# Sixteen of 24 layer-input tiles turned by DMA transposes instead of TensorE

### What does this kernel compute?

```python
h = relu(layernorm(x))                            # x: 16 graphs, 512 nodes, 384 features, f32
q, k, v = h @ Wq + bq, h @ Wk + bk, h @ Wv + bv   # 12 heads of 32
s = where(adj > 0, q @ k.T / sqrt(32) + beta * adj, -9e15)
x = x + softmax(s) @ v
g = relu(layernorm(x))
for wl, bl, ws, bs, wr, br, gain, shift in layers:      # 2 layers
    a = softmax(g @ g.T / sqrt(384)) * adj
    a = a / (a.sum(-1) + 1e-10)
    ctx = upper(a) @ (g @ wl.T + bl) + diag(a) * (g @ ws.T + bs) + lower(a) @ (g @ wr.T + br)
    g = relu(layernorm(ctx) * gain + shift)
x = x + g
```

### What was edited?

`CROSSBAR` lists 16 pieces: the four of `h1` of graph 1, the eight of `xt` of graph 0, and the four of `xt` of graph 1's first layer. For these, ScalarE and VectorE split the tile as it lies (nodes on partitions) into a ring of two buffers `nat`, and SP issues one DMA transpose of the two f16 parts (128 partitions x 768 elements, 192 KB) into `ht`. The other eight tiles go by TensorE as before. `h1_t` is gone: the attention inputs use `ht` too, so a DMA transpose first waits until the products of the input before are done. SP's other transfers get new slots, a new order of issue. The slots of all other engines stay.

```diff
+CROSSBAR = [("h1", 1, t) for t in range(T)] + [("xt", 0, k) for k in range(LAYERS * T)] + [("xt", 1, t) for t in range(T)]
+NAT_RING = 2
...
-put("wl", 0, -119.6, -82.6, -70.5, -68.9, -55.3, 44.4, first=3)
-put("rw", 0, 81.8)
-put("sl", 1, -69.4, -49, 20.4, 31.3, 31.3, 134.2)
-put("pk", 1, -35.3, 20.3, 111.9, 111.9, 174.9, 183)
+put("wl", 0, -119.6, -82.6, -70.5, 22.7, 25.5, 36.6, first=3)
+put("rw", 0, 34)
+put("sl", 1, 18.6, 18.7, 20.4, 31.3, 31.3, 42)
+put("pk", 1, 18.8, 20.3, 33, 33.1, 64.5, 64.6)
 put("ad", 0, 37.5)
-put("ad", 1, 206.5)
+put("ad", 1, 91)
...
+    "sp": {"h1": 1.2, "xt": 0.6},
...
-        h1_t = sb("h1_t", [P, 2, C, N], F16)
         ht = sb("ht", [P, 2, C, N], F16)
+        nat = sb("nat", [P, NAT_RING, 2, D], F16)
...
+        def wait_crossed(eng, i):
+
+            for j in range(max(0, i - NAT_RING + 1), i + 1):
+                eng.wait_ge(crossed[j % NAT_RING], 16 * (j // NAT_RING + 1))
+
+        def wait_input(eng, kind, b, k):
+
+            if (kind, b, k) in CROSSBAR:
+                wait_crossed(eng, CROSSBAR.index((kind, b, k)))
+            else:
+                eng.wait_ge(emptied[kind], by_pe(kind, b, k))
...
                 elif kind == "u":
 
                     t = k % T
-                    pe.wait_ge(emptied["xt"], PER["xt"] * b + k - t + T)
+                    wait_input(pe, "xt", b, k - t + T - 1)
...
+                elif (kind, b, k) in CROSSBAR:
+                    i, t = CROSSBAR.index((kind, b, k)), k % T
+                    act.wait_ge(ln_out[LN1 if kind == "h1" else LN2 if k < T else CTX], T * b + t + 1)
+                    if i >= NAT_RING:
+                        act.wait_ge(crossed[i % NAT_RING], 16 * (i // NAT_RING))
+                    nc.scalar.activation(nat[:, i % NAT_RING, 0, :], xn[:, t, :], ACT.Relu).then_inc(nat_hi, 1)
...
+                elif (kind, b, k) in CROSSBAR:
+                    i = CROSSBAR.index((kind, b, k))
+                    dve.wait_ge(nat_hi, i + 1)
+                    nc.vector.scalar_tensor_tensor(out=nat[:, i % NAT_RING, 1, :], in0=xn[:, k % T, :], scalar=0.0,
+                                                   in1=nat[:, i % NAT_RING, 0, :], op0=ALU.max,
+                                                   op1=ALU.subtract).then_inc(nat_lo, 1)
...
+            def cross(kind, b, k):
+                i, t = CROSSBAR.index((kind, b, k)), k % T
+                sp_q.wait_ge(nat_lo, i + 1)
+
+                if kind == "h1":
+                    sp_q.wait_ge(filled["qk"], PER["qk"])
+                    sp_q.wait_ge(filled["v"], PER["v"])
+                elif (b, k < T) == (0, True):
+                    sp_q.wait_ge(filled["qk"], B * PER["qk"])
+                    sp_q.wait_ge(filled["v"], B * PER["v"])
+                elif k < T:
+                    sp_q.wait_ge(filled["u"], PER["u"] * b)
+                    sp_q.wait_ge(filled["pr"], PER["pr"] * b)
+                else:
+                    sp_q.wait_ge(filled["u"], PER["u"] * b + T)
+                    sp_q.wait_ge(filled["pr"], PER["pr"] * b + MATS * T)
+                sp_q.dma_start_transpose(
+                    ht[:, :, :, nodes(t)].rearrange("p a c q -> p (a c) q"),
+                    nat[:, i % NAT_RING, :, :].rearrange("p a d -> p (a d)")).then_inc(crossed[i % NAT_RING], 16)
...
+                elif (kind, b, k) in CROSSBAR:
+                    cross(kind, b, k)
```

More of the change, by code:

```diff
@@ L80, with by_pe @@
 SCORE_BANKS, TURN_BANKS, SIDE_BANKS = (0, 1), (2, 3), (6, 7)
+CROSSBAR = [("h1", 1, t) for t in range(T)] + [("xt", 0, k) for k in range(LAYERS * T)] + [("xt", 1, t) for t in range(T)]
+NAT_RING = 2
+def by_pe(kind, b, k):
+    return sum((kind, bb, kk) not in CROSSBAR for bb, kk in pieces_to(PER[kind], b, k))
 LATE_BANKS = (4, 5)
@@ L165, in in_slots @@
     for (kind, b, k), slot in sorted(SLOTS.items(), key=lambda w: (w[1] + lags.get(w[0][0], 0), w[0])):
-        if engine != "pe" or kind in PER:
+        if engine != "pe" or kind in PER and (kind, b, k) not in CROSSBAR:
             slot += lags.get(kind, 0)
@@ L175, in place_banks @@
     table, last, r = {}, {b: None for b in SIDE_BANKS}, 0
-    order = sorted((w for w in SLOTS if w[0] in PER), key=lambda w: (SLOTS[w], w))
+    order = sorted((w for w in SLOTS if w[0] in PER and w not in CROSSBAR), key=lambda w: (SLOTS[w], w))
     ring = list(SIDE_BANKS)
@@ L335, in build @@
         h1_hi = sem("h1_hi")
+        nat_hi = sem("nat_hi")
+        nat_lo = sem("nat_lo")
+        crossed = [sem(f"crossed{r}") for r in range(NAT_RING)]
         xt_hi = sem("xt_hi")
@@ L441, in take_bank @@
                 elif before:
-                    pe.wait_ge(emptied[before[0]], PER[before[0]] * before[1] + before[2] + 1)
+                    kind, b, k = before
+                    due = by_pe(kind, b, k) if kind in ("h1", "xt") else PER[kind] * b + k + 1
+                    pe.wait_ge(emptied[kind], due)
                 return ps[:, bank, :]
@@ L476, in piece @@
                     for span in [nodes(t) for t in range(T)] if (b, k) == (0, 0) else [slice(0, N)]:
-                        pe.wait_ge(emptied["h1"], T * b + span.stop // P)
+                        wait_input(pe, "h1", b, span.stop // P - 1)
                         last = split_product(dst[:, span], lambda c, a: w16[:, WQ + k % 2, c, a, nodes(k // 2)],
-                                             lambda c, a: h1_t[:, a, c, span], range(C))
+                                             lambda c, a: ht[:, a, c, span], range(C))
                 elif kind == "v":
-                    pe.wait_ge(emptied["h1"], T * b + k + 1)
+                    wait_input(pe, "h1", b, k)
                     if b == 0 and k == 0:
                         pe.wait_ge(w_lo[WV], 1)
-                    last = split_product(dst[:, 0:D], lambda c, a: h1_t[:, a, c, nodes(k)],
+                    last = split_product(dst[:, 0:D], lambda c, a: ht[:, a, c, nodes(k)],
                                          lambda c, a: w16[:, WV, c, a, :], range(C))
@@ L513, in piece @@
                     layer, t, mat = k // (MATS * T), k % (MATS * T) // MATS, k % MATS
-                    pe.wait_ge(emptied["xt"], PER["xt"] * b + T * layer + t + 1)
+                    wait_input(pe, "xt", b, T * layer + t)
                     if b == 0:
@@ L651, in step @@
                     nc.scalar.activation(xn[:, k, :], xn[:, k, :], ACT.Relu).then_inc(relued, 1)
+                elif (kind, b, k) in CROSSBAR:
[4 more added lines that the diff above has]
+                    nc.scalar.activation(nat[:, i % NAT_RING, 0, :], xn[:, t, :], ACT.Relu).then_inc(nat_hi, 1)
                 elif kind in ("h1", "xt"):
-                    act.wait_ge(filled[kind], PER[kind] * b + k + 1)
-                    into = h1_t if kind == "h1" else ht
+                    act.wait_ge(filled[kind], by_pe(kind, b, k))
+                    into = ht
                     nc.scalar.activation(into[:, 0, :, nodes(k % T)], by_chunk(bank_of(kind, b, k)), ACT.Relu).then_inc(
@@ L773, in normalise @@
                     if norm == LN1 and b or norm == LN2 and b == 0:
-                        dve.wait_ge(filled["h1"], T * (b if norm == LN2 else b - 1) + t + 1)
-                        if norm == LN2:
-                            dve.wait_ge(filled["h1"], B * T)
+                        if norm == LN1:
+                            dve.wait_ge(filled["h1"], t + 1)
+                        else:
+                            dve.wait_ge(nat_lo, T)
                     elif norm == LN2:
@@ L790, in step @@
             def step(kind, b, k):
-                src = bank_of(kind, b, k) if kind in PER else None
+                src = bank_of(kind, b, k) if kind in PER and (kind, b, k) not in CROSSBAR else None
                 if kind == "wr":
@@ L808, in step @@
                     normalise(k // T, b, k % T)
+                elif (kind, b, k) in CROSSBAR:
[4 more added lines that the diff above has]
+                                                   op1=ALU.subtract).then_inc(nat_lo, 1)
                 elif kind in ("h1", "xt"):
                     t = k % T
-                    dve.wait_ge(h1_hi if kind == "h1" else xt_hi, PER[kind] * b + k + 1)
-                    into = h1_t if kind == "h1" else ht
+                    dve.wait_ge(h1_hi if kind == "h1" else xt_hi, by_pe(kind, b, k))
+                    into = ht
                     nc.vector.scalar_tensor_tensor(out=into[:, 1, :, nodes(t)], in0=by_chunk(src), scalar=0.0,
```

### Where does the old version spend its time?

One profiled execution on the slowest core, in us unless ns is written; L12 is line 12 of the kernel. 1 busy time (PEld: TensorE's weight loads), 2 busy tenths in 40 slices (PEclk: granted clock), 3 DMA queues, 4 the chain that ended last, 5 costly groups with the idle time before them and its releaser, 6 DMA issues.

```text
span 303.3 us, 7264 instructions; the slowest of 8 cores (300.8 to 303.3 us)
## 1 busy us (share of the span) xinstructions
PE 286.0 (94%) x2579; PEld 189.3 (62%) x2579; DVE 246.8 (81%) x686; ACT 181.3 (60%) x433; POOL 143.8 (47%) x190
## 2 busy tenths in 40 slices
PE   6989999999999999999999999999989989999990
PEld 2545657656667766777778676776655656665650
DVE  2769899887879984798989798879786799959796
ACT  1437999899897881769467594965433351216410
POOL 4499870550785575244115014715486023621563
PEclk9999999999999999999999999999999999999997
DMA  6891020148518960050000000030100000000002
GB/s 147 261 319 36 4 78 2 38 120 219 162 43 246 271 171 0 3 138 2 3 0 2 0 3 3 0 140 0 54 27 29 0 2 0 0 3 1 2 0 104
DMA packets 13795, 20.00 MB, mean 66 GB/s; under 512 B 1344, under 2 KB 10816, under 8 KB 13632
## 3 DMA queue, kind: packets, MB, share of 16 engines
q1 hardware_dynamic: 12608, 18.09, 20.2%
q10 hardware_dynamic: 1152, 1.45, 1.8%
HBM read 16.39 MB, written 3.15 MB: 64 GB/s over the span
## 4 chain that ended last, share of the span: by engine, by line
PE 71%; DVE 10%; POOL 10%; DMA 3%; issue 3%; ACT 1%; SPq 1%; DVEq 0%; POOLq 0%
PE ps L449 24%; PE ps L455 18%; PE ps L534 11%; PE ps L494 6%; PE ps L507 6%; PE ps L562 3%; DMA u_sb<-in_weights 3%; POOL hs L970 3%; PE ps L549 2%; POOL maskb L976 2%; POOL ln_rs L944 1%; DVE ln_st L763 1%; PE ps L500 1%; DVE u_sb L852 1%; POOL maskb L973 1%
## 5 line engine op out<-in xcount | busy, mean ns | idle before, releaser
L449 PE MATMUL ps<-w,ht 128*128 128x384 f16 x432 | 75.9, 326 | 0.1
L603 ACT ACTIVATE sp<-sp,neg_max 128x512 f32<-128x512 f32 x96 | 69.2, 722 | 6.3 <-DVE neg_max L722 6.1
L722 DVE CUSTOM_DVE_ANT_0 sp<-ps,maskb 128x512 f32<-128x512 f32 x96 | 64.5, 686 | 8.0 <-PE ps L549 4.7
L615 ACT ACTIVATE pt<-ps 128x512 f32<-128x512 f32 x81 | 47.9, 593 | 18.1 <-PE ps L455 16.7
L449 PEld LDWEIGHTS ps<-w,ht 128*128 128x128 f16 x432 | 42.1, 98 | 25.9 <-DVE ht L813 0.5
L455 PE MATMUL ps<-ident,sp 128*128 128x128 f32 x384 | 57.3, 276 | 0.7 <-issue 0.5
L455 PEld LDWEIGHTS ps<-ident,sp 128*128 128x128 f32 x384 | 44.5, 141 | 13.1 <-issue 6.8
L990 POOL TENSOR_TENSOR h<-hf,h 128x384 f16<-128x384 f32 x32 | 30.0, 949 | 46.3 <-ACT h L678 46.1
L1003 POOL TENSOR_TENSOR x_res<-x_res,o_n 128x128 f32<-128x128 f32 x24 | 11.6, 490 | 50.0 <-DVE o_n L842 49.9
L534 PE MATMUL ps<-h,wt 128*128 128x384 f16 x144 | 26.7, 326 | 0.0
L449 PE MATMUL ps<-h_t,w 128*128 128x512 f16 (+1 forms) x135 | 25.2, 336 | 0.0
(11 more groups left out here) (94 smaller groups left out, 491.2 us busy)
## 6 DMA issues: line engine op xcount, KB each, us to landing
u_sb<-in_weights SPq DMA_DIRECT2D x4, 576.0 KB, 8.8
adj_mix<-in_adj SPq DMA_DIRECT2D x2, 1024.0 KB, 6.3
row_t<-in_rows SPq DMA_DIRECT2D x1, 1920.0 KB, 17.6
adj_mix<-in_weights SPq DMA_DIRECT2D x3, 576.0 KB, 5.7
q_pack<-heads SPq DMA_DIRECT2D x12, 128.0 KB, 3.4
k_pack<-heads SPq DMA_DIRECT2D x12, 128.0 KB, 3.8
out<-x_res SPq DMA_DIRECT2D x8, 192.0 KB, 1.9
maskb<-in_adj SPq DMA_DIRECT2D x4, 256.0 KB, 8.8
```

The source lines that it names most:

```text
L449: last = nc.tensor.matmul(dst, left(c, a), right(c, b), start=(n == 0), stop=(n == len(terms) - 1))
L603: nc.scalar.activation(sp[:, r, :], sp[:, r, :], ACT.Exp, bias=neg_max[:, n:n + 1], scale=-1.0, accum_out=z_att[:, n:n + 1]).then_inc(expe ...
L615: nc.scalar.activation(pt[:, (UNITS * i + n) % PT_RING, :], ps[:, TURN_BANKS[n % 2], :], ACT.Copy).then_inc(pt_ready[0], 1)
L722: nc.vector.tensor_tensor_reduce(sp[:, r, :], ps[:, bank, :], maskb[:, t, :], -SCORE_SCALE, BIG, ALU.add, ALU.min, neg_max[:, n:n + 1]).th ...
```

### How fast was the old version?

| | before |
|---|---|
| time, median of 3 | 305.11 us (303.61 to 309.69) |
| span of the profiled execution, slowest core | 303.3 us (cores: 300.8 to 303.3) |
| TensorE busy | 286.0 us, 94% |
| VectorE busy | 246.8 us, 81% |
| ScalarE busy | 181.3 us, 60% |
| GpSimd busy | 143.8 us, 47% |
| share of the chain that ended last: TensorE, VectorE, GpSimd, DMA | 71%, 10%, 10%, 3% |
| mean granted TensorE clock, cores of die 0, of die 1 (median) | 0.993, 0.993 |

### Did it help?

New time over old: 1.1124, so slower.

The changed kernel took 338.87 us (median of 4 runs, 338.36 to 339.84), 1.1124 times the time of the kernel before on the same chip (95% interval 1.1074 to 1.1175): 11% slower. The ratio is of fast runs alone; the median of before next to it, 307.25 us, holds two slow ones (309.4 and 309.69 us).

A forecast was written before the change was run, and what follows sets the result against it. The prediction took TensorE, busy 94% of the span, to bound the kernel; 5.3 us gained from transposes against some 4.5 us of stalls meant hardly any change: 305 us, range 299 to 315, within 2% at 0.58.

The forecast's parts named there:

- That TensorE bounds the kernel, and that a stall of it costs the end: Whole kernel: TensorE is busy 94% of the span; time taken off it shortens the end, waits lengthen it.
- The length of one transposing DMA, put at 3 us from copies of 192 and 256 KB: Behind each tile's two passes: 3 us, estimated from copies taking 1.9 and 4.2 us from issue to landing.
- the way that was named for the other side: Transposing DMA takes 6 us or queues: four chains lose 3 us more each, about 315 us; slower by over 2%: 0.28.
- The stalls, put at 4.5 us: TensorE waiting for transposing DMAs in three crossed graph layers: some 4.5 us lost together, against 5.3 us gained.
- The sum: Over the crossed inputs: some 4.5 us of stalls lost against 5.3 us of transposes gained, hardly any change.
- the working that gave 1.5 to 2 us for a margin of 2.7 us: Graph 0's first input: 2.7 us held transposes and two passes of about 0.5 us; 3 us more comes on top.
- the 1.8 us of graph 1's first layer: Graph 1's first layer: short margin from transposes at 231.32 to products at 233.11, about 1.5 us of stall.
- the 1 us of graph 0's second layer: Graph 0's second layer: called similar to the first but looser, about 1 us of stall.
- The gain of 5.3 us from 48 transposes: TensorE: 16 x 3 transposes removed, each tile's three holding it 0.33 us, so 16 tiles give back 5.3 us.
- One pass each of ScalarE and VectorE per tile, about the same work: Splits of crossed tiles: ScalarE and VectorE still do one pass each per tile, now out of SBUF, about the same work.
- The attention input, said to have slots to spare: Attention input of graph 1: has slots to spare, so no stall was counted there.
- SP's slots, said to be neutral: SP's rewritten slots: they move loads that have slack and should be neutral.

### Why was the prediction wrong?

The main cause: the products of TensorE stand in a fixed order right behind the turn of their input, and a DMA transpose puts 2.8 us from issue to landing where 0.33 us of TensorE had been. With the transposing DMAs still running, but the products not waiting for them (they then read older data), the kernel took 310.96 us in place of 338.87, 1.0191 in place of 1.1124 times the time before. So 28.5 of the 34.3 us lost (the ratios, of a time of 305 us) are the wait for landings and what follows from it.

- **That TensorE bounds the kernel, and that a stall of it costs the end.** Right, and it was the mechanism of the loss: span less busy time of TensorE went from 17.3 to 42.6 us, 25.3 us more.
- **The length of one transposing DMA, put at 3 us from copies of 192 and 256 KB.** Right: 2.7 to 3.2 us, median 2.8, on the slowest core. So the way that was named for the other side, a DMA of 6 us or one that queues behind its neighbours, did not happen; the kernel was slower without it. The Trainium skill, "Advanced Engine Details and Errata", section "X-Bar Transpose (TRN2)", calls such transposes as fast as regular DMAs. Here the whole transfer took longer, 2.8 us against 2.0 us for a copy of 192 KB to HBM, and the measurement decides.
- **The stalls, put at 4.5 us.** Wrong, and the step that failed. The prediction took the gap of TensorE between the last turn and `u` (the product of a layer input with itself, which needs all four tiles), added one landing per layer, and stopped. On the slowest core TensorE waited 21.9 us for landings:

| | predicted stall | waits for landings |
|---|---|---|
| attention input of graph 1 | none | 1.1 us |
| graph 0, layer 1 | 1.5 to 2 us | 2.3 + 5.0 us |
| graph 0, layer 2 | about 1 us | 2.1 + 2.3 us |
| graph 1, layer 1 | about 1.5 us | 2.6 + 1.2 + 2.8 + 2.7 us |

  Three things were left out. First, `u` is not the only piece that waits: the projections of single tiles wait too, 10.8 us in all against 10.0 us of `u`. Second, landings stand in series: the split of the next tile comes in the lists of ScalarE and VectorE behind a pass over a projection that itself waits for a landing. Moving eight splits ahead of those passes, with a ring of four buffers in place of two, gave 319.29 us, 19.9 us back with landings no shorter. Third, the clock. The sum had slips of its own, which are small beside this: the working that gave 1.5 to 2 us for a margin of 2.7 us gives some 2.4 to 2.9 us for the 1.8 us of graph 1's first layer, not 1.5, and the 1 us of graph 0's second layer rested on no row.
- **The clock, not in the sum at all.** After gaps of 2 to 5 us the granted clock fell to a mean of 0.83 to 0.85 in the three stretches of 31 to 35 us around the crossed layers, and matmuls there took up to twice as long (nine of them 4.00 us in place of 2.10 at a granted clock of 0.50). Idle matmuls in the gaps alone gave 328.25 us, 10.9 us back. These amounts overlap, since an edit that shortens the gaps also saves the clock, and are not to be added up.
- **The gain of 5.3 us from 48 transposes.** Right as work of TensorE, but none of it reached the end. With the landings off the path TensorE was busy for 281.0 and 281.7 us on the two cores whose clock stayed highest (0.995), against 285.5 to 286.1 us on the cores before: 4 to 5 us less. Its idle time grew by more. On core 0 it went from 17.3 to 24.3 us with the landings off the path, and to 25.7 us with the splits moved ahead as well, and these kernels were 1.9 and 1.8% slower than before (1.0191, interval 1.0143 to 1.0240; 1.0182, interval 1.0102 to 1.0260). The traces show where. In the first, three waits in the crossed layers come to 6.1 us: 1.1 and 2.5 us for VectorE's half of a split, and 2.5 us behind ScalarE, whose split waited for a buffer of the ring. In the second, five waits in the same layers come to 8.5 us (1.3, 1.4, 2.3, 1.4 and 2.1); the longest is again for ScalarE, whose split there waited for the normalised tile.

  Some 1.2 us are idled ahead of these layers, in the attention of graph 0, where ScalarE is nearly as full as TensorE. Windows of core 0, the kernel before and then the one with the landing out (columns: busy us of TensorE, its weight loads, VectorE, ScalarE, GpSimd; then the granted clock, DMA share, GB/s):

```profile
38.00:70.00 32.00, 31.57 (x349) 20.17 (x350) 28.23 (x77) 29.83 (x74) 14.29 (x15) 1.00 0.24 73
```

```profile
38.00:70.00 32.00, 30.37 (x336) 18.61 (x335) 27.45 (x75) 29.84 (x73) 13.47 (x15) 1.00 0.43 101
```

  TensorE has 1.2 us less to do in that stretch and idles them, while ScalarE's 29.8 of 32 us are what they were. Why the waits of these two kernels come out as they do stays open. The lists were laid out for turns on TensorE, and the PSUM banks of the pieces that are left rotate in another order; no run shows that either is the reason, or that another order of the lists would bring the gain to the end.
- **One pass each of ScalarE and VectorE per tile, about the same work.** Right: 181.3 and 181.6 us busy on ScalarE, 246.8 and 248.2 us on VectorE, before and after.
- **The attention input, said to have slots to spare.** Nearly right: its products waited 1.1 us for landings in the whole run.
- **SP's slots, said to be neutral.** Right within 0.3%: with them and the single buffer, but all tiles turned by TensorE, the kernel took 305.53 us, ratio 1.0028.

### What carries over to other kernels?

When a short step on the bounding engine is replaced by a DMA, don't price one latency per stage: list every piece that waits for its result, and then, in the list of each engine that prepares the next DMA, what stands ahead of it. If that waits for an earlier landing, latencies add up. The Trainium skill, "DMA: Bandwidth & Descriptors", section "Rules for kernel authors", says to issue early, compute, and wait late; the runs agree, since splitting eight tiles earlier, so that their transposes could be issued earlier, took the ratio from 1.1124 to 1.0471 (with a ring of four buffers in place of two). But a piece moved ahead in a fixed list can also hold up what now stands behind it: with the landings off the path, the early splits gave nothing (1.0182 against 1.0191). And a stall of TensorE is dearer than its idle time: here 25.3 us of idling came with some 14.0 us of slower matmuls, an estimate (TensorE's busy time went from 286.0 to 294.7 us although transposes counted at 5.3 us were gone).

### What did the runs show of the hardware?

SP is held about 1.2 us by the issue of one such transpose of 128 partitions by 768 f16 elements (1195 to 1896 ns, median 1196), which had been no term of the prediction. The 16 transposes move in small packets: those under 512 B went from 1,344 to 14,144, 800 for each of 192 KB. Matmuls that compute nothing kept, put into the gaps, made the changed kernel 10.9 us faster, with the granted clock of its cores at 0.983 to 0.996 in place of 0.949 to 0.969.
